# Causal attention in a fused transformer layer: the second and fourth diagonal block share one score unit

### What is the reference?

```python
qkv = (x @ w_qkv).reshape(Bx, Lx, 3, 16, 64)
scores = einsum('bhqd,bhkd->bhqk', q, k) / sqrt(64)
scores = where(causal, finfo.min, scores)        # causal = triu(k=1)
out = einsum('bhqk,bhkd->bhqd', softmax(scores), v)
x = layernorm(x + out.reshape(Bx, Lx, 1024) @ w_out)
# ternary_linear(x, w): w -> sign(w) * (|w| > 0.5 * mean|w|), x -> x / rms(x)
h = gelu(ternary_linear(x, w_up))                # 1024 -> 4096, exact gelu
x = layernorm(x + ternary_linear(h, w_down))     # 4096 -> 1024
```

### What does the change do?

The units of the second block (`4c + 1`, 384 queries wide) and the fourth (`4c + 3`, 128 wide) become one. The fourth block's scores go to the first 128 columns of the score buffer, the second block's to the other 384; one exponential covers all 512 columns of both heads, and one masking the first 256. The third block (256 wide) is a unit by itself and comes last, so the accumulation in `pv` now ends with it. The shares by which other work is handed out are 1 for the joined unit and 0.5 for the last one. A chunk has `4c + 3` units rather than `4c + 4`.

```diff
--- before.py
+++ after.py
@@ -480,11 +480,18 @@
     o_tok, ast_tok = {}, {}
     aT_read = {}
 
-    def emit_qk(p, c, j):
+    def parts(c, js):
+
+
+
+        rows = [(j, max(0, j - 4 * c), 0) for j in js]
+        if len(js) == 2:
+            rows[1] = (js[1], 3, -384)
+        return rows
+
+    def emit_qk(p, c, js):
         u = state["u"]
         state["u"] += 1
-        r = j - 4 * c
-        off = 128 * r if r > 0 else 0
         slot = KV_SLOT[p]
         sct = sc[u % 2]
         pbt = u % NPB
@@ -494,42 +501,51 @@
         else:
             q = qs[:, c % 2, p - G1]
             T.after(qload_tok[c])
-        T.after(k_tok[p, j // 4], exp_tok.get(u - 2))
-        for h in range(2):
-            T.put("matmul", sct[:, h, off:512],
-                  kt[64 * h:64 * h + 64, slot, 128 * j:128 * j + 128],
-                  q[64 * h:64 * h + 64, off:512], start=True, stop=True,
-                  tile_position=(64 * h, 0))
+        rows = parts(c, js)
+        T.after(k_tok[p, js[-1] // 4], exp_tok.get(u - 2))
+        for j, r, shift in rows:
+            for h in range(2):
+                T.put("matmul", sct[:, h, 128 * r + shift:512 + shift],
+                      kt[64 * h:64 * h + 64, slot, 128 * j:128 * j + 128],
+                      q[64 * h:64 * h + 64, 128 * r:512], start=True,
+                      stop=True, tile_position=(64 * h, 0))
         tq = T.done()
+        off = 0 if len(js) == 2 else 128 * rows[0][1]
         A.after(tq, pv_tok.get(u - NPB), b_tok[p, c])
         col = p * NCH + c
         A.put("activation", pb[:, pbt, :, off:512], sct[:, :, off:512],
               AF.Exp, bias=bias[:, col:col + 1], scale=0.125)
         tok = exp_tok[u] = A.done()
-        if r >= 0:
+        if js[0] >= 4 * c:
             V.after(tok, ctok)
-            m = pb[:, pbt, :, off:off + 128]
+            n = len(js)
+            m = pb[:, pbt, :, off:off + 128 * n].rearrange(
+                "p h (n q) -> p h n q", q=128)
             V.put("tensor_tensor", m, m,
-                  bass.AP(tri, 0, [[128, 128], [0, 2], [1, 128]]), ALU.mult)
+                  bass.AP(tri, 0, [[128, 128], [0, 2], [0, n], [1, 128]]),
+                  ALU.mult)
             tok = V.done()
-        pend.append((u, p, c, j, tok))
+        pend.append((u, p, c, js, tok))
 
     def emit_pv():
-        u, p, c, j, tok = pend.popleft()
+        u, p, c, js, tok = pend.popleft()
         slot = KV_SLOT[p]
-        r = max(0, j - 4 * c)
-        T.after(tok, v_tok[p, j // 4])
-        if j == 0:
+        T.after(tok, v_tok[p, js[-1] // 4])
+        if js[0] == 0:
             T.after(state["pv_free"])
-        for h in range(2):
-            for s in range(r, 4):
-                T.put("matmul", pv[:, h, 66 * s:66 * s + 65],
-                      pb[:, u % NPB, h, 128 * s:128 * s + 128],
-                      vs[:, slot, j, 65 * h:65 * h + 65],
-                      start=(j == 0 and s == 0), stop=(j == 4 * c + s),
-                      skip_group_check=True)
+
+        last = {0: 4 * c, 1: 4 * c + 1, 2: 4 * c + 2, 3: 4 * c + 2}
+        for j, r, shift in parts(c, js):
+            for h in range(2):
+                for s in range(r, 4):
+                    T.put("matmul", pv[:, h, 66 * s:66 * s + 65],
+                          pb[:, u % NPB, h,
+                             128 * s + shift:128 * s + shift + 128],
+                          vs[:, slot, j, 65 * h:65 * h + 65],
+                          start=(j == 0 and s == 0), stop=(j == last[s]),
+                          skip_group_check=True)
         pv_tok[u] = T.done()
-        if j == 4 * c + 3:
+        if js[-1] == 4 * c + 2:
             if c == NCH - 1:
                 att_end[p] = pv_tok[u]
                 kv_free[slot] = pv_tok[u]
@@ -668,7 +684,9 @@
             q_h[:, :, 512 * c:512 * c + 512].rearrange("g p n -> p g n"))
 
     def att_units(pairs, c):
-        return [(p, c, j) for p in pairs for j in range(4 * c + 4)]
+        units = [(j,) for j in range(4 * c + 1)]
+        units += [(4 * c + 1, 4 * c + 3), (4 * c + 2,)]
+        return [(p, c, js) for p in pairs for js in units]
 
     att_tok, wo_tok, w8l_tok = {}, {}, {}
 
@@ -709,7 +727,7 @@
             (wup8_h, wdn8_h)[t][:, 8192 * q:8192 * q + 8192])
 
     def drain(lag):
-        while pend and len(pend) > lag + (pend[0][3] == 0):
+        while pend and len(pend) > lag + (pend[0][3][0] == 0):
             emit_pv()
 
     side_pace = 64 * 3600.0 / (G1 * full * 0.92 - 45.0)
@@ -732,7 +750,7 @@
                     work.step()
                 load_q(0)
             for unit in units:
-                wide = min(4, 4 - (unit[2] - 4 * unit[1])) / 4.0
+                wide = 0.5 if unit[2] == (4 * c + 2,) else 1.0
                 emit_qk(*unit)
                 left = work.left()
                 rate = left / max(to_do, 1.0)
@@ -1001,10 +1019,10 @@
             pace = total / len(units)
             if s == 2:
                 pace *= 2.0
-            for two_units in zip(units[0::2], units[1::2]):
-                for unit in two_units:
+            for n in range(0, len(units), 2):
+                for unit in units[n:n + 2]:
                     emit_qk(*unit)
-                work.pull(2 * pace)
+                work.pull(pace * len(units[n:n + 2]))
                 drain(LAG)
             work.add(*last)
             if s % 2 == 1 and c + 2 < NCH:
```

### What did one profiled run look like?

One profiled execution on the slowest core, in us unless ns is written; L12 is line 12 of the kernel. 1 busy time (PEld: TensorE's weight loads), 2 busy tenths in 40 slices (PEclk: granted clock), 3 DMA queues, 4 the chain that ended last, 5 costly groups with the idle time before them and its releaser, 6 DMA issues.

```text
span 2228.8 us, 54671 instructions; the slowest of 8 cores (2221.4 to 2228.8 us)
## 1 busy us (share of the span) xinstructions
PE 2128.0 (95%) x21250; PEld 1310.0 (59%) x21250; DVE 1267.4 (57%) x2292; ACT 1349.0 (61%) x1436; POOL 354.8 (16%) x574
## 2 busy tenths in 40 slices
PE   5999999899999999999999999999999999999998
PEld 2555555555555555566656756656656746657665
DVE  2466666676677674456555645555545535445654
ACT  1588898789888898733344445455565575665111
POOL 4222121222222221201110110011010110100110
PEclk9999999999999999999999999999999999999999
DMA  9236444343434345301101110011010100100100
GB/s 155 65 113 163 134 141 140 91 123 105 123 105 126 96 115 155 124 1 46 51 20 39 39 46 32 21 46 32 20 37 22 39 20 21 51 11 30 39 20 20
DMA packets 77948, 154.72 MB, mean 69 GB/s; under 512 B 27392, under 2 KB 45952, under 8 KB 76672
## 3 DMA queue, kind: packets, MB, share of 16 engines
q1 hardware_dynamic: 70880, 134.44, 18.8%
q0 software_dynamic: 6816, 16.78, 4.8%
HBM read 134.42 MB, written 33.55 MB: 75 GB/s over the span
## 4 chain that ended last, share of the span: by engine, by line
PE 85%; DVE 5%; ACT 5%; issue 3%; DMA 1%; DVEq 0%; POOL 0%; ACTq 0%; POOLq 0%
PE mm L76 61%; PE sc L76 13%; PE pv L76 11%; ACT pb L76 4%; ACT L76 1%; DVE ast L76 1%; DVE kt L76 1%; DMA xT<-xt 1%; DVE nrm L76 1%; DVE vs L76 0%; DVE pb L76 0%; DVE qt L76 0%; DVE yb L76 0%; DVE rec L76 0%; ACT hT L76 0%
## 5 line engine op out<-in xcount | busy, mean ns | idle before, releaser
L76 ACT ACTIVATE pb<-sc,bias 128x1024 bf16<-128x1024 f32 (+3 forms) x1152 | 1160.2, 1042 | 423.9 <-PE sc L76 408.6
L76 PE MATMUL mm<-wdn,hT 128*128 128x512 fp8e4 x2048 | 479.3, 380 | 0.0
L76 PEld LDWEIGHTS pv<-vs,pb 128*128 128x128 bf16 x8448 | 364.0, 98 | 170.7 <-issue 44.1
L76 PE MATMUL pv<-vs,pb 128*128 128x65 bf16 x8448 | 409.0, 194 | 24.7 <-DVE ast L76 17.5
L76 ACT ACTIVATE hT<-mm 128x512 bf16<-128x512 f32 x256 | 152.9, 597 | 343.9 <-PE mm L76 343.3
L76 PEld LDWEIGHTS mm<-wdn,hT 128*128 128x128 bf16 x2048 | 186.7, 98 | 243.6 <-issue 51.6
L76 PE MATMUL mm<-xT,wq 128*128 128x512 bf16 x1024 | 307.3, 390 | 15.1 <-DMA xT<-xt 15.1
L76 PE MATMUL sc<-qt,kt 64*128 64x512 bf16 (+3 forms) x1440 | 269.0, 370 | 2.7 <-ACT pb L76 2.4
L76 PE MATMUL mm<-xnT,wupa 128*128 128x256 bf16 x2048 | 231.1, 273 | 2.3 <-ACT hT L76 1.3
L76 PEld LDWEIGHTS mm<-xnT,wupa 128*128 128x128 fp8e4 x2048 | 198.2, 98 | 28.2 <-issue 4.2
L76 DVE TENSOR_TENSOR hsq<-hT 128x512 f32<-128x512 bf16 x240 | 166.0, 692 | 57.5 <-ACT hT L76 53.0
(11 more groups left out here) (63 smaller groups left out, 1774.2 us busy)
## 6 DMA issues: line engine op xcount, KB each, us to landing
wr<-w_up SPq DMA_DIRECT2D x64, 512.0 KB, 3.8
wr<-w_down SPq DMA_DIRECT2D x64, 512.0 KB, 3.7
yb<-x SPq DMA_DIRECT2D x32, 512.0 KB, 3.3
out<-yb SPq DMA_DIRECT2D x32, 512.0 KB, 2.6
xT<-xt POOLq DMA_DIRECT2D x16, 512.0 KB, 35.9
wq<-w_qkv POOLq DMA_DIRECT2D x24, 256.0 KB, 6.6
att_s<-ast SPq DMA_DIRECT2D x40, 128.0 KB, 3.1
atto<-att_s SPq DMA_DIRECT2D x8, 640.0 KB, 4.3
```

The lines of the kernel that those rows point to most:

```text
L76: ins = ops[op](*args, **kw)
```

### How fast was the old version?

| what | value |
|---|---|
| time, median of 3 runs | 2234.31 us (2232.63 to 2281.22) |
| the profiled execution's own time | 2230.4 us |
| its span on the slowest core | 2228.8 us (others from 2221.4) |
| TensorE matmul (PE) busy | 2128.0 us (95%), 21250 instructions |
| TensorE weight load (PEld) busy | 1310.0 us (59%), 21250 instructions |
| ScalarE (ACT) busy | 1349.0 us (61%), 1436 instructions |
| VectorE (DVE) busy | 1267.4 us (57%), 2292 instructions |
| chain that ended last | PE 85%, DVE 5%, ACT 5% |

### What was predicted before the run?

TensorE was taken to bound the kernel, busy for 2128.0 of 2228.8 us. 6 us from TensorE and 3 us of waits made 9 us off 2234.3, or 2225 us, between 2213 and 2236.

### What happened to the run time?

Run time went down by 0.87%.

| what | before | after |
|---|---|---|
| time, median of all executions | 2234.31 us | 2214.25 us |
| the same, without the executions named below | 2233.39 us | 2214.06 us |
| ratio after to before | | 0.9913, 95% interval 0.9900 to 0.9927 |
| the profiled execution's own time | 2230.4 us | 2214.06 us |
| span on the slowest core | 2228.8 us | 2212.5 us |

In some executions of either kernel the cores of one die, or of both, show a lower granted clock and take longer; the ratio and all times from here on leave those out. The changed kernel is 19 us faster by the medians, 16 to 22 us by the interval. The two profiled executions lie 16.3 us apart. Of that, 14.0 us are there by the end of pairs 0 to 4, which hold 40 of the 64 diagonals, and 0.9 us come in pairs 5 to 7.

A forecast was written before the change was run, and what follows sets the result against it.

The forecast's parts named there:

- 6 us from TensorE: On TensorE, joining units on the 64 diagonals saves between nothing and 11.5 us; half was taken, 6 us.
- 3 us from waits: Of the 14.2 us that score matmuls waited for the exponential on TensorE, 3 us come back.
- a diagonal saves 0.18 us: On TensorE, units of 384 and 128 columns (0.26 + 0.24 us) become one of 512 (0.32 us); 11.5 us in all.
- may wait for the first two to stream: On TensorE, the joined unit's second two weight loads may wait for its first two matmuls; then nothing is saved there.
- 0.24 us for the fourth block: On TensorE, 128-column score matmuls hold off the next weight load until 0.24 us after their start.
- 16 us freed and 3 us of them felt: On ScalarE, 64 exponentials fewer at 0.25 us fixed cost free 16 us; 3 us come back as shorter score waits.
- The forecast's way to a slower kernel: Longer masking on VectorE and four last value matmuls delay evictions and epilogue: about 16 us, ending at about 2250 us.

### Why the prediction had the direction right and the size wrong

The prediction was 9 us off the time of before, 2225 us, with 6 us from TensorE and 3 us from waits. Measured were 19 us. The range, 2213 to 2236 us, holds the result of 2214 us close to its edge; the gain was forecast at half its size. Of the two profiled executions, 16.3 us apart, TensorE's busy time gave 11.7 us where 6 were forecast, and its idle time 4.6 us where 3 were. The 3 us that are left lie in the scatter between executions: the profiled one of the kernel before took 2230.4 us, the median is 2233.39 us.

**What bounds the kernel.** TensorE, as forecast. With the joined unit's exponential and masking put back in two, so that ScalarE and VectorE had as many instructions as before the change, the kernel took 2216.96 us against 2232.05 us for the kernel before on the same chip: 15.1 us of the gain stayed.

**The main cause.** The joined unit removes visits of TensorE to the score matmuls (unbroken runs of them), and a visit costs some 0.2 us beyond its columns. The score matmuls use 64 rows of the array for each head, all others 128. In the timeline the same two projection matmuls take 0.44 us to the next start when value matmuls follow and 0.54 us when scores follow; and a run of scores holds the next weight load off for 0.10 us beyond its columns (0.32 us for one unit, 0.54 us for two). With 48 visits fewer, 937 to 889, TensorE's busy time fell from 2128.0 to 2116.3 us at the same 21250 matmuls. With the two pairs of scores taken apart again and nothing else changed but the place of some value matmuls, 55 visits came back, the busy time rose by 11.0 us to 2127.3 us, and the kernel took 2227.84 us. A sign of this cost stands in the weight loads. In the changed kernel's timeline the first load of a run of scores starts 0.01 us ahead of its matmul (636.64 and 636.65 us), and the first load behind the run starts with its matmul (both at 636.97 us), where the load of value matmuls behind projections starts 0.21 us ahead of its own (637.20 and 637.41 us). The Trainium skill says, in TensorEngine Tiling (Array Packing), Key Properties, that changing the tiling mode, not only the tile, drains TensorE. The trace agrees as far as every change costs time, 0.10 us on the way in and 0.10 us on the way out; the page gives no time, and no run here shows the drain by itself.

**The step that failed.** The forecast was that a diagonal saves 0.18 us "if the joined unit behaves like one of 512 columns", and of 64 x 0.18 = 11.5 us it took half, 6 us, since the second two weight loads "may wait for the first two to stream". They don't: the four loads lie within 0.11 us, and the four matmuls take 0.32 us, exactly one unit of 512 columns. So TensorE's term was 11.7 us by busy time, not 6 us.

That the 11.5 us before the halving come so close is luck, since three errors nearly cancel. The 0.18 us was read from the start of the scores to the load behind them, which holds the cost of leaving a visit and not that of entering it. That 0.10 us is ahead of the scores, in the time that the value matmuls or projections before them seem to take. Against that, leaving saves only 0.10 us: the forecast took 0.24 us for the fourth block (128 wide), and with the two pairs of scores taken apart it held TensorE for 0.16 us. The row that the forecast read most likely holds a wait: the value matmuls that follow need a masking, and it had ended only 0.12 us before their first load (rows of the kernel before):

```profile
648.83 0.29 DVE L76 TENSOR_TENSOR pb<-pb,tri_s 128x256 bf16<-128x256 bf16 x1
...
649.24 0.25 PEld L76 LDWEIGHTS pv<-vs,pb 128*128 128x128 bf16 x6
```

And it isn't 64 visits: in pairs 5 to 7 two units share a visit, and only 9 are saved on 24 diagonals. By rows 48 x 0.20 = 9.6 us; by busy time 11.7 us, which is good to about 3 us.

**ScalarE's share.** Forecast were 16 us freed and 3 us of them felt. ScalarE's busy time fell by 10.2 us, not 16, as exponentials that follow each other closely overlap in the records: their durations added up one by one, from 1152 of 1042 ns on average to 1088 of 1089 ns, fell by some 16 us. Splitting the joined exponential again cost 4.2 us, 2217.89 against 2213.67 us on the same chip, with TensorE's busy time unchanged. The 3 us were the right kind and somewhat small. They don't show as waits of the scores for the exponential alone, which fell by only 2.4 us.

**The other side.** The forecast's way to a slower kernel was a longer masking in VectorE's queue that delays evictions (VectorE's copies of finished projections) and the epilogue (its work at the end of a chunk), 16 us. The waits for the evictions of the projections did rise, by 6.7 us in sum, but the wait for the epilogue fell by 5.1 us. With the exponential in two the kernel had the ratio 0.9934 with the long masking and 0.9933 with the masking in two as well, so the long masking cost nothing that shows. Ending the chunk with the third block, tried alone, gave a ratio of 0.9995 (0.9984 to 1.0006).

**What stays open.** Some 10 to 12 us for the visits and 4 us for the exponentials make 14 to 16 us, about what lies between the two profiled executions; executions of the kernel before scatter by 3 us and more, so what else there may be is too small to tell. A control meant to price visits alone, with the same values brought ahead of all four score matmuls, took 2221.16 us; it added 13 visits and 3.4 us of idle time. Against it the 42 visits more of the kernel with the scores apart cost 6.7 us, 0.16 us each. So a visit costs 0.16 to 0.24 us. The new shares by which other work is handed out were not put back alone. The kernel with the scores apart had them too and kept only 4.2 us of the gain, about what the exponentials are worth, so little is left for them.

### What carries over to other kernels?

Where matmuls on 64 rows for each head alternate with matmuls on 128 rows, count how often TensorE changes between the two: here each visit cost some 0.2 us, half of it in the rows ahead of the visit, and short blocks pay it in full: blocks of 384 and 128 columns held TensorE for 0.26 and 0.16 us by themselves and for 0.32 us in one run, with the way in still to come on top. Join short blocks so that they share a visit, and count the visits that really go: where two units already stand next to each other, joining saves little. Fewer instructions on an engine that isn't the bottleneck can still give something back: some 4 of ScalarE's 10 us came through.

### What did the runs show of the hardware that was not expected?

Two pairs of score matmuls on 64 rows, four weight loads in all, stream without a gap: loads within 0.11 us, 0.32 us to the next load, as for one pair of 512 columns. One masking of 512 elements to a partition takes 0.42 us in the row below where one of 256 takes 0.29 us, so the joined masking, though twice as wide, takes less than twice as long and less than the two that it stands for.

```profile
637.25 0.29 DVE L76 TENSOR_TENSOR pb<-pb,tri_s 128x256 bf16<-128x256 bf16 x1 [1.50 <-ACT pb L76]
...
638.36 0.42 DVE L76 TENSOR_TENSOR pb<-pb,tri_s 128x512 bf16<-128x512 bf16 x1 [0.15 <-ACT pb L76]
```

These are rows of VectorE in the timeline of the changed kernel.
